# A mixture of experts over every row, replaced by blocks of rows sorted by expert

**Profiler page.** How to read it: one execution, slowest core, us unless ns; L and a number is a source line. 1 busy time by engine, 2 the same in 40 slices (tenths; PEclk the granted TensorE clock), 3 DMA queues, 4 the chain that set the end, 5 groups by cost and what they waited for, 6 DMA issues and landing times. The chain is left out here.

```text
span 1219.7 us, 20445 instructions
## 1 busy us (share of the span) xinstructions
PE 1073.7 (88%) x6743; PEld 780.8 (64%) x6750; DVE 816.2 (67%) x1469; ACT 572.4 (47%) x1022; POOL 264.2 (22%) x383
## 2 busy tenths in 40 slices
PE   2889999873899999999996599999999999996776
PEld 1555555542666766766774378888888878884454
DVE  5778888815556535545445567788877778875886
ACT  1268878763443232232222444454544454542674
POOL 3112221100000000000000234333433344431771
PEclk9989999985899999999997799999999999999899
DMA  4243343213221000000001200000000000000001
GB/s 135 98 133 123 124 141 120 88 39 96 78 65 52 1 1 1 0 0 0 1 0 39 99 6 5 6 5 4 4 9 4 4 4 4 0 1 1 10 26 35
DMA packets 41585, 47.64 MB, mean 39 GB/s; under 512 B 8577, under 2 KB 34258, under 8 KB 41490
## 3 DMA queue, kind: packets, MB, share of 16 engines
q1 hardware_dynamic: 41522, 46.82, 12.0%
HBM read 27.21 MB, written 6.68 MB: 28 GB/s over the span
## 5 line engine op out<-in xcount | busy, mean ns | idle before, releaser
L485 ACT ACTIVATE a_probs<-a_p 128x512 f32<-128x512 f32 x256 | 140.1, 595 | 57.5 <-PE a_p L293 55.4
L380 DVE TENSOR_REDUCE a_mx<-a_p 128x4 f32<-128x1024 f32 x128 | 153.3, 1219 | 15.3 <-PE a_p L271 15.3
L1600 POOL TENSOR_SCALAR c_ms<-c_ssq 128x4 f32<-128x4 f32 x80 | 16.4, 205 | 612.1 <-DVE c_ssq L1351 612.1
L916 DVE TENSOR_TENSOR m_sg<-m_sg,m_u 128x512 f32<-128x512 f32 x68 | 46.7, 687 | 147.1 <-PE m_u L725 139.3
L1015 ACT ACTIVATE m_sg<-m_g 128x512 f32<-128x512 f32 x68 | 40.7, 599 | 215.1 <-PE m_g L725 214.9
L293 PE MATMUL a_p<-a_stack 32*128 32x256 f32 x512 | 92.9, 332 | 16.4 <-ACT a_probs L485 12.9
L293 PEld LDWEIGHTS a_p<-a_stack 32*128 32x128 f32 x512 | 60.9, 187 | 63.5 <-ACT a_probs L485 43.8
L1497 ACT ACTIVATE c_sq<-c_pj 128x512 f32<-128x512 f32 x80 | 47.8, 598 | 97.9 <-PE c_pj L1194 97.9
L1192 PE MATMUL c_pj<-c_w_hi,c_in_hi 128*128 128x512 f32 x192 | 85.7, 446 | 8.8 <-DVE c_w_lo L1334 7.1
L1264 PE MATMUL c_out<-c_w_hi,c_o_hi 128*128 128x256 f32 x256 | 87.1, 340 | 1.7 <-DVE c_o_lo L1389 1.7
L1603 POOL TENSOR_TENSOR c_rms<-c_ms,c_half_neg 128x4 f32<-128x4 f32 x80 | 81.4, 1018 | 12.2 <-POOL c_ms L1600 0.6
(11 more groups left out here) (246 smaller groups left out, 2675.4 us busy)
## 6 DMA issues: line engine op xcount, KB each, us to landing
a_stack<-a_split SPq DMA_DIRECT2D x48, 256.0 KB
stage<-in_mix_w_dram SPq DMA_DIRECT2D x17, 384.0 KB, 3.0
stage<-in_att_w_dram SPq DMA_DIRECT2D x10, 512.0 KB, 3.9
a_out_dram<-a_heads_out SPq DMA_DIRECT2D x16, 256.0 KB, 2.1
a_bit_f<-in_bit_w_dram SPq DMA_DIRECT2D x12, 256.0 KB, 3.2
x<-in_x_dram SPq DMA_DIRECT2D x4, 512.0 KB, 4.1
a_ctx<-in_ctx_dram SPq DMA_DIRECT2D x4, 512.0 KB, 5.0
a_val<-a_out_dram SPq DMA_DIRECT2D x16, 128.0 KB, 2.8
```

What stands on the lines that cost most here:

```text
L380: nc.vector.tensor_reduce(out, p1[pair][:].rearrange("p (i c s) -> p i c s", i=2, c=2), AX.X, ALU.max, negate=True).then_inc(s["max_done"], 1)
L485: nc.scalar.activation(probs[g % 2][:, j, :, :].rearrange("p c t -> p (c t)"), p2[k % 2][:], ACT.Exp).then_inc(s["exp_done"], 1)
```

**Starting point.**

- median of 3 runs: 1221.02 us (1219.6 to 1227.14)
- profiled execution: 1221.49 us, span 1219.7 us
- TensorE busy: 1073.7 us (88%)
- VectorE busy: 816.2 us (67%)
- ScalarE busy: 572.4 us (47%)
- GpSimd busy: 264.2 us (22%)
- granted TensorE clock, mean: 0.959

**Computes.**

```python
shared = silu(x @ sh_gate_w.T) * (x @ sh_up_w.T) @ sh_down_w.T        # inner size 704
probs = softmax(x @ router_weight.T)                                   # 8 experts
top_v, top_i = top_k(probs, 2); top_v = top_v / top_v.sum(-1)
for e in range(8):                                                     # inner size 176
    gu = x @ gate_up_proj[e].T
    out += (silu(gu[:, :176]) * gu[:, 176:]) @ down_proj[e].T * combine[:, e:e + 1]
out += sigmoid(x @ shared_gate_w.T) * shared
x = x + tanh(g_ffn[0]) * out                                           # x is layer-normalised where it enters
```

**Modification.** The shared expert alone stays dense: 6 chunks for each of four groups. Routing is done once for all tokens; VectorE counts rows per expert (with two products on TensorE), rounds each expert's count up to blocks of 128 rows, and gives each token two places in a table of 39 blocks in device memory. GpSimd scatters the normalised rows there by 32 indirect transfers. TensorE reads the 39 blocks' owners into registers and addresses the expert's weights by them. Block results are stored in a second table, from which 32 indirect transfers gather each token's two results; VectorE adds them, weighted. The row table is cleared by 13 transfers of 384 KB issued during `attention0`. The four groups and the blocks are all unrolled.

```diff
+            def load_rows(i):                                   # SyncE
+                wait(sp, s["tr_ready"], len(ORDER) + i - 3)
+                sp.dma_start(row_in[i % 4], rows_dram[i * P:(i + 1) * P, :]).then_inc(row_at[i % 4], 16)
+            def store_results(i):
+                sp.wait_ge(s["y_out"], i + 1)
+                sp.dma_start(results_dram[i * P:(i + 1) * P, :], row_y[i % 3]).then_inc(y_stored[i % 3], 16)
+            sp.wait_ge(s["scattered"], 32 * B)
+            for i in range(4):
+                load_rows(i)
+            for i in range(ROW_TILES):
+                store_results(i)
+                if ready(i + 4):
+                    load_rows(i + 4)
...
+            def up(m):                                          # TensorE
...
+                        nc.tensor.matmul(bank[:], w_hi[:, col:col + P], x[0][:, kc, :], start=kc == 0, stop=False)
+                        nc.tensor.matmul(bank[:], w_lo[:, col:col + P], x[0][:, kc, :], start=False, stop=False)
+                        last = nc.tensor.matmul(bank[:], w_hi[:, col:col + P], x[1][:, kc, :], start=False, stop=kc == 1)
...
+            def down(m):
...
+                for t in range(TILES):
+                    out = acc[t // 2][:, (t % 2) * D:(t % 2 + 1) * D]
+                    hi, lo = (h[m % 2][:, t * S:(t + 1) * S] for h in (h_hi, h_lo))
+                    nc.tensor.matmul(out, hi, w_hi[:, col:col + D], start=False, stop=False)
+                    nc.tensor.matmul(out, hi, w_lo[:, col:col + D], start=False, stop=False)
+                    last = nc.tensor.matmul(out, lo, w_hi[:, col:col + D], start=False, stop=j == SHARED_CHUNKS - 1 and t % 2 == 1)
...
+            def turn_rows(i):
+                pe.wait_ge(row_at[i % 4], 16 * (i // 4 + 1))
...
+                    last = nc.tensor.transpose(misc[i % 2][:, kc * P:(kc + 1) * P], row_in[i % 4][:, kc * P:(kc + 1) * P], ident[:])
...
+            def expert(which, w, at, cols):
+                return w[:, bass.ds(which, 1), at:at + cols].rearrange("p o c -> p (o c)")
+            def row_up(i, which):
+                wait(pe, s["split_lo"], len(ORDER) + i + 1)
+                wait(pe, s["mul_done"], TOTAL + i - 1)
+                for kc in range(2):
+                    hi, lo = (t[i % 2][:, kc * P:(kc + 1) * P] for t in (row_hi, row_lo))
+                    wh, wl = (expert(which, w, kc * 2 * INNER, 2 * INNER) for w in (experts_hi, experts_lo))
+                    out = g_ps[i % 2][:, 0:2 * INNER]
...                                             # hi by wh, hi by wl, lo by wh
+            def turn_hidden(i): ...             # two transposes, after mul_done of block i
+            def row_down(i, which): ...         # six products of 256 columns, after h_lo of block i
...
+            owners = {i: pe.value_load(owner[0:1, i:i + 1], min_val=0, max_val=EXPERTS - 1) for i in range(ROW_TILES)}
+            for i in range(-2, ROW_TILES + 1):
+                if ready(i + 2):
+                    turn_rows(i + 2)
+                if i == -2:
+                    down(TOTAL - 1)
+                if ready(i + 1):
+                    row_up(i + 1, owners[i + 1])
+                if ready(i):
+                    turn_hidden(i)
+                if ready(i - 1):
+                    row_down(i - 1, owners[i - 1])
...
+            def row_out(i):                                     # ScalarE
+                wait(act, s["down_done"], TOTAL + i + 1)
+                if i >= 3:
+                    act.wait_ge(y_stored[i % 3], 16 * (i // 3))
+                copy(row_y[i % 3], acc[i % 2][:, 0:D]).then_inc(s["y_out"], 1)
...
+            for b in range(B):                                  # GpSimd
+                for k in range(2):
+                    at = index[:, k * B + b:k * B + b + 1]
+                    pool.indirect_dma_start(rows_dram[:], bass.IndirectOffsetOnAxis(ap=at, axis=0), xn[:, b, :], None).then_inc(s["scattered"], 16)
+            for k in range(3):
+                pool.wait_ge(y_stored[k], 16 * len(range(k, ROW_TILES, 3)))
+            for b in range(B):
+                wait(pool, s["comb_done"], 2 * (b - 1))
+                for k in range(2):
+                    at = index[:, k * B + b:k * B + b + 1]
+                    pool.indirect_dma_start(gathered[b % 2][:, k, :], None, results_dram[:],
+                                            bass.IndirectOffsetOnAxis(ap=at, axis=0)).then_inc(y_in[b % 2], 16)
```

More of the change, by code:

```diff
@@ L604, with mixture @@
 M_STAGES = 4
[L605 to L610, removed]
+SHARED_CHUNKS, INNER, EXPERT_COLS = 6, 176, 1216
+PIECE_COLS, CHUNKS = 6 * P, 19
+EXPERT_BASE = SHARED_CHUNKS * PIECE_COLS
+ROW_TILES = 39
+ZERO_PIECES, ZERO_TILES = 13, 3
+W_COLS = PIECE_COLS
+PAD = 8
+ROUTE = {name: i + 1 for i, name in enumerate("""zero_runs zero_runs_b zero_ends zero_ends_b row_means
+    logits max_logit less_max shared_sign
+    max1 at1 rank1 first1 pick1 without1 max2 at2 rank2 first2 pick2 both
+    weight1 sum1 weight2 sum2 total inverse share1 share2 shared_plus shared_share gated
+    counts run1 run2 run4 run8 blocks blocks_up blocks_down end1 end2 end4
+    starts bases places row1 index1 row2 index2 index
+    passed owner owner_max owner_int""".split())}
+def mixture(nc, mem, shared, weights, router, upper, rank, tile_rank):
     xres, ident, gates, stats = shared["x"], shared["ident"], shared["gates"], shared["stats"]
+    rows_dram, results_dram = shared["rows_dram"], shared["results_dram"]
     def sb(name, shape, dt=F32):
@@ L649, in mixture @@
[L649 to L655 removed]
+    half_neg = sb("half_neg", [P, B])
+    xn = sb("xn", [P, B, D])
+    x_hi = [sb(f"x_hi{i}", [P, 2, TOK], F32R) for i in range(2)]
@@ new lines, in mixture @@
+    x_lo = [sb(f"x_lo{i}", [P, 2, TOK], F32R) for i in range(2)]
+    e = sb("e", [P, B, EXPERTS + 1])
+    r1 = sb("r1", [P, B])
+    m1 = sb("m1", [P, B, EXPERTS])
+    m2 = sb("m2", [P, B, EXPERTS])
+    both = sb("both", [P, B, EXPERTS])
+    sums = sb("sums", [P, 3, B])
+    share = shared["share"]
+    index_f = sb("index_f", [P, 2, B])
+    index = shared["index"]
+    runs = [sb(f"runs{i}", [P, PAD + B, EXPERTS]) for i in range(2)]
+    ends = [sb(f"ends{i}", [P, PAD + EXPERTS]) for i in range(2)]
@@ new lines, in mixture @@
+    zero_row = sb("zero_row", [1, P], F32R)
+    starts = sb("starts", [P, EXPERTS])
+    passed = sb("passed", [1, 40, EXPERTS])
+    owner_f = sb("owner_f", [1, 40])
+    owner = sb("owner", [1, 40], I32)
+    sg = [sb(f"sg{i}", [P, TOK]) for i in range(2)]
+    h_hi = [sb(f"h_hi{i}", [P, TOK], F32R) for i in range(2)]
+    h_lo = [sb(f"h_lo{i}", [P, TOK], F32R) for i in range(2)]
+    row_in = [xn[:, i, :] for i in range(4)]
+    row_sg = [xn[:, 4 + i, :] for i in range(2)]
+    row_h = [xn[:, 6 + i, :] for i in range(2)]
@@ L700, in route_logits @@
[L700 to L725, removed]
@@ new lines, in logits @@
+            def logits(i):
+                wait(pe, s["split_lo"], i + 1)
+                for t in range(TILES):
+                    at = 16 * (TILES * ORDER[i] + t)
+                    for k, (x, r) in enumerate(itertools.product((x_hi, x_lo), (router_hi, router_lo))):
+                        for kc in range(2):
+                            last = nc.tensor.matmul(acc[0][:, at:at + EXPERTS + 2], x[i % 2][:, kc, t * S:(t + 1) * S],
+                                                    r[:, kc, :], start=k == 0 and kc == 0, stop=k == 3 and kc == 1)
+                last.then_inc(s["lg_ready"], 1)
@@ L730, in up, with count @@
+            def count():
+                wait(pe, s["route"], ROUTE["both"])
+                mask = both[:].rearrange("p b e -> p (b e)")
+                for k in range(2):
+                    last = nc.tensor.matmul(misc[0][:, k * P:(k + 1) * P], upper_sb[:, k, :], mask, start=True, stop=True)
+                last.then_inc(s["cnt_ready"], 1)
+            def up(m):
+                n, j = chunk_of(m)
+                if n == 0:
                     wait(pe, s["hi_w"], j + 1)
                     wait(pe, s["lo_w"], j + 1)
-                if j == 0:
-                    wait(pe, s["split_hi"], n + 1)
-                    wait(pe, s["split_lo"], n + 1)
@@ L736, in up @@
[L736 to L755, removed]
+                if m < 2:
+                    wait(pe, s["split_lo"], 4)
+                elif j == 0:
+                    wait(pe, s["split_lo"], 3 + n)
@@ L756, in down @@
+            def down(m):
+                n, j = chunk_of(m)
                 wait(pe, s["h_hi"], m + 1)
                 wait(pe, s["h_lo"], m + 1)
+                if m == 0:
+                    wait(pe, s["route"], ROUTE["logits"])
                 if j == 0:
-                    wait(pe, s["yt_done"], 2 * n)
-                for fh in range(2):
-                    last = three(acc[fh][:], j, (4 + fh) * P, h_hi[j % 3][:], h_lo[j % 3][:], j == 0, j == last_chunk)
-                last.then_inc(s["down_done"], 1)
@@ L764, in transpose_y @@
```

(331 more changed lines are left out.)

392 lines of the change are left out of this document (132 added, 260 removed).

**Estimate beforehand.** Blocks bound by loads waiting behind result stores: dense work to 440 us, reads 10, blocks 285, gathers 45, so second attention near 780 instead of 660, 115 to 120 later; 1335 us, between 1265 and 1420 in 8 cases of 10.

**Effect.** Change in run time: +10.0%.

The changed kernel takes 1344.31 us (median of 4 runs, 1341.23 to 1345.35) against 1220.31 us: a ratio of 1.1004, 95% interval 1.0964 to 1.1044. Its profiled execution took 1345.35 us, span 1343.4 us, with a mean granted clock of 0.853 (0.959 before).

A forecast was written before the change was run, and what follows sets the result against it.

The forecast's parts named there:

- the copy out: In each of the 39 blocks, copying out the result and its signals was put at about 0.7 us.
- circle: In the blocks, each load of block i+4 waits behind block i's result store; 7.3 us a block, 285 us for 39.
- the products alone: TensorE's own work in one block, four transposes and twelve products, put at about 2.3 us.
- a turn of 6.3 us at full clock: One block's products, result copy, store issue and next load in sequence, 6.3 us before any allowance for a lowered clock.
- a load 2.8 us beside a store: In the blocks, a 128 KB row load was put at at least 2.0 us, nearer 2.8 beside a store.
- issuing the store: In each block, issuing the store of its result on SyncE's queue was put at 0.5 us.
- The 1 us for the clock: Allowance per block for half-idle TensorE's lowered clock, 1 us more, raising 6.3 us to 7.3.
- 39 reads: Before the blocks, reading 39 owners into TensorE registers was put at 10 us.
- 16 pairs: At the mixture's end, 32 indirect gathers in pairs per tile, 2.8 us a pair, 45 us with TensorE idle.
- the chunks end near 440: At the mixture's start, routing and then 24 dense chunks of 4.2 us each were to end near 440 us.
- my course: The mixture's predicted timeline: dense work to 440, reads 10, blocks 285, gathers 45, second attention near 780 us.
- The other side: Cheaper load and copy, full clock: block 4 us, gathers 30 us, end near 1185 us; faster by over 1% 0.09.

**Why the prediction was right.**

**The main cause, shown.** The prediction was slower, 1335 us, for the reason that decided it: the load of block i+4 stood on SyncE's queue behind the store of block i's result, the last thing that TensorE makes before it needs block i+4. Every block after the first four therefore paid for the copy out, the issue of a store and a whole load with TensorE idle. With the loads put ahead of the stores and nothing else changed the kernel took 1181.57 us instead of 1344.31, and its ratio to the kernel before went from 1.1004 to 0.9673. The order of two issues turned a gain of 3% into a loss of 10%; the idea of sorting rows by expert was not at fault.

**What a circle costs.** In the changed kernel a block took 253.1 / 39 = 6.5 us; I had put it at 7.3. The first four blocks did not wait, as their loads went out ahead of any store; I had charged them too. The 35 turns of this circle that waited took 6.8 us each. With the loads ahead a block took 2.11 us at clock 1.00; I had put the products alone at 2.3, which was close. With the circle kept, but products that nobody reads filling its gap, the clock was 1.00 and a turn took 5.4 us. So the waiting of the circle costs 5.4 - 2.1 = 3.3 us a turn, and the clock that it lowers 1.4 more; 35 turns of these 4.7 us are 164 us, and the loads put ahead gave back 162.7. The step that was off is the size of the waiting: I had a turn of 6.3 us at full clock, 0.9 too much, mostly because I allowed a load 2.8 us beside a store where it landed in 2.2. For the copy out I had 0.7 and for issuing the store 0.5 without a row behind them; with the gap so filled they took 0.73 (571.24 to 571.97) and 0.36 (571.97 to 572.33). The 1 us for the clock was 0.4 too little.

**How the clock comes in.** With TensorE busy 27.20 of 50 us in the blocks, the clock was granted at 0.60, a mix of its two levels, 2.4 GHz at 1.00 and 1.2 GHz at 0.50; with TensorE busy without gaps, or 42.43 of 50 us with the gaps filled, it was 1.00; and with no product at all 0.50. The Trainium skill, page "TensorE: Matmul & The Clock Gate", section "Part 1: The HAM clock gate (the "warmup" mystery)", says that the throttled level is the default and activity releases it; the trace agrees, 0.50 in the gathers and 1.00 in unbroken blocks. The mean granted clock of a stretch also counts time in which TensorE stands idle, and does not by itself give the pace of the products: with one register read, 550 to 600 us was granted 0.74 and not 0.60, and yet a turn took 6.8 us there too and products of 352 columns started 0.29 us apart (563.67 to 563.96), where they start 0.16 apart with the loads ahead.

**The register reads.** I put 39 reads at 10 us, with no row behind it; they held TensorE for 24.2 us, 0.62 us each on average. With one read for all blocks, which then all multiply by one expert's weights, the kernel took 1322.31 us, 22.0 us less. This term was mis-sized by 14 us.

**The gathers.** I estimated 16 pairs at 2.8 us, 45 us, from a load's landing; it was 53.8 us to the next stage's start. The pace came out right, 2.87 us a pair (15 pairs from 734.22 to 777.26), but for another reason, so that was luck. In the trace GpSimd is occupied 0.95 us by each indirect transfer and starts them 1.25 us apart, and after four of them it waits about 1 us for VectorE to free a buffer: 5.74 us for four, of which the issue is 5.0. GpSimd's issue, not the landing of 2.7 us, makes most of that pace. What I left out lies at the ends: 3.0 us from the copy of the last result to the first gather, while the last stores land, and 7.7 us from the issue of the last pair to the next stage. No run changed the gathers; this is read from the trace alone. The Trainium skill, page "DMA: Bandwidth & Descriptors", section "Anatomy of one DMA — SWDGE (gpsimd) path", fits about 2.0 us fixed and 436 KB per us for one transfer on GpSimd's path, 2.3 us for 128 KB as an estimate; the 2.7 us here are near that.

**Routing and dense chunks.** I had the chunks end near 440, some 40 us for routing and gaps beside the products; TensorE's last dense product but those of the last down came at 453.65. Two things made that, read from the trace and not tried alone. The first gate product came 25.5 us later than before, since all 16 tiles' logits, 128 small products, now stand ahead of it, at a granted clock of 0.52. And the dense part took 128.6 us, where a chunk inside a group took 4.22 us (420.61 to 424.83), as summed, which is 101 us for 24. Of the 27 us between, 12.6 are waits of TensorE: 9.3 us in three waits until VectorE has added a group's results, and 3.3 for the first down product. The rest is small products between the groups and products at a lower clock (0.91 granted over the stretch).

**The sum.** Against my course the chunks ended 14 us late, the reads took 14 us more and the gathers 9 more, and the blocks 32 us less: 785 us for the start of the second attention where I had said 780. That the total came within 10 us is partly luck, since errors of both signs met in it; the reason was tested by itself and stands.

**The other side.** The way to a faster kernel that I named was a shorter load and a full clock, 4 us a block. A full clock alone left 5.4 us. The real way was to take the load out of the circle.

**What to carry to other kernels.**

A queue that issues in order ties a load to every wait ahead of it: before counting buffers, follow one buffer's load back through the issuing engine's program and see which wait stands ahead of it. Here four row buffers helped the first four blocks alone, since each later load was issued behind a store that depended on the last work before it. A consumer that waits on such a circle pays twice where its clock falls in the gaps, so the gap's price is measured with the circle opened, not from the wait alone (105 us of waits, 162.7 us of gain).

**What the runs showed of the hardware.**

- Reading 39 values into TensorE registers, one after another, held TensorE for 24.2 us, 0.62 us each on average; a single read left no gap that shows.
- Indirect transfers of 128 rows of 1 KB were issued by GpSimd mostly 1.25 us apart and landed in 2.7 to 3.0 us, where a plain 128 KB load from SyncE landed in 2.2.
- Addressing the weights by a register did not slow the products: in the kernel with the loads ahead TensorE was busy 50.00 of 50 us, and 256-column products still started 0.12 us apart.
- Clearing the table by 13 transfers of 384 KB during the first attention cost nothing that shows: the mixture's first transfer was issued at 285.47 us, and at 285.76 before.
